# Output products of a pair gathered ahead of the next pair's K projection, copied by ScalarE and added by GpSimd; the convolution in two runs

### What is the reference?

```python
q, k, v = (split(t) for t in jnp.split(x @ w_qkv, 3, axis=-1))
ck = jnp.einsum('bhnti,hoit->bhno', kb, kc_w) + kc_b[None, :, None, :]   # kb = k + k_pos in blocks
cv = jnp.einsum('bhnti,hoit->bhno', vb, vc_w) + vc_b[None, :, None, :]   # vb = v + v_pos in blocks
...
comp = jnp.einsum('bhij,bhjd->bhid', cattn, cv)
local = local_attention(q, k, v)
out = (cw[..., 0:1] + cw[..., 1:2]) * local + cw[..., 2:3] * comp
attn = out.transpose(0, 2, 1, 3).reshape(b, n, H * DH) @ w_out
...
x = x + attn + ffn(xn)
```

### What does the change do?

In each of the pairs but the last, the four products `y(0)` to `y(3)` no longer stand at the pair's end: they are made at the beginning of the next pair, all together, after the small selection matmuls and ahead of `k0`, the first half of the K projection. For them ScalarE copies each bank into one of two SBUF buffers `y_s`, and GpSimd adds the buffer to `acc`; a new semaphore `y_added` keeps ScalarE from a buffer that GpSimd has not read. The last pair keeps its products at its end, with VectorE adding. The convolution's last 48 steps of t run in one piece ahead of `turn_probs(3)`, and VectorE reads their result (`conv_out`) earlier. Left out of the diff are the declaration of `y_added` and the moving of six small prologue tiles, which now share the space of the tile `c_p` and those behind it.

```diff
@@ -143,9 +146,8 @@
         w_abs = s_neg[:].rearrange("p a b c -> p (a b c)")
         
         g_f = [t[:, 512 * m:512 * m + 512] for t in (w_abs, v_T) for m in range(2)]
+        y_s = [sb(f"y_s{n}", [P, 512]) for n in range(2)]
         gate = sb("gate", [P, NP, 2, T, 2])
-        bn = sb("bn", [P, T, 6])
-        mv = sb("mv", [P, T, 2])
         ncol = sb("ncol", [P, T, 2])
         lsum = sb("lsum", [P, T, 2])
@@ -221,6 +224,9 @@
 
             def ordinal(self, name, items=PAIR_ITEMS):
                 return self.p * (RING_PER_PAIR // 2) + (RING0 // 2 + items.index(name) // 2 + 1)
+
+            def ahead(self):
+                return Pair(self.i - (self.s == 0), 1 - self.s)
 
         def ring_wait_free(pe, b, ordinal):
             pe.wait_ge(emptied[b], ordinal - 1)
@@ -411,6 +417,14 @@
                     pool.tensor_tensor(out=prob[:, b % 4, :, lo:KW], in0=prob[:, b % 4, :, lo:KW],
                                        in1=rloc[:, b].unsqueeze(2).broadcast_to([P, 2, KW - lo]), op=ALU.mult).then_inc(p_ready, 1)
 
+                def y_add(j):
+                    pool.wait_ge(emptied[j % 2], pr.ahead().ordinal(f"y{j}"))
+                    a = acc[:, 2 * j:2 * j + 2].rearrange("p b c -> p (b c)")
+                    pool.tensor_tensor(out=a, in0=a, in1=y_s[j % 2][:], op=ALU.add).then_inc(y_added, 1)
+
+                if pr.p:
+                    for j in range(4):
+                        y_add(j)
                 scale(0)
                 scale(1)
                 pool.wait_ge(outw_in[s], (i + 1) * 16)
@@ -588,9 +602,9 @@
                 pr = Pair(i, s)
                 p, nx = pr.p, pr.nxt
 
-                def item(name, fn):
+                def item(name, fn, pr=pr, items=PAIR_ITEMS if prep else LAST_ITEMS):
                     b = int(name[1]) % 2
-                    ring_wait_free(pe, b, pr.ordinal(name, PAIR_ITEMS if prep else LAST_ITEMS))
+                    ring_wait_free(pe, b, pr.ordinal(name, items))
                     fn(ring[b]).then_inc(filled[b], 1)
 
                 def turn_probs(step):
@@ -640,7 +654,7 @@
                               pc_T[:].rearrange("p (s b n) -> p b s n", s=2, b=T)[:, 4 * half:4 * half + 4],
                               start=(half == 1), stop=(half == 0), skip_group_check=True).then_inc(comp_done, 1)
 
-                def y(j):
+                def y(j, pr=pr, items=PAIR_ITEMS if prep else LAST_ITEMS):
                     half = j // 2
 
                     def f(ps):
@@ -650,9 +664,9 @@
                                 last = pe.matmul(ps[:, m * DIM:(m + 1) * DIM], x[:, half, c:c + P], w[:], start=(n == 0), stop=(n == 2))
                         return last
 
-                    pe.wait_ge(o_evac, p * 2 + (half + 1 + FREE_BANK))
-                    pe.wait_ge(ow_split, p * 2 + 2)
-                    item(f"y{j}", f)
+                    pe.wait_ge(o_evac, pr.p * 2 + (half + 1 + FREE_BANK))
+                    pe.wait_ge(ow_split, pr.p * 2 + 2)
+                    item(f"y{j}", f, pr, items)
 
                 pe.wait_ge(conv_evac, p + 1)
@@ -661,6 +675,9 @@
                               start=True, stop=True, skip_group_check=True)
                 pe.matmul(cv_ps, sel_v[:].rearrange("p a b -> p (a b)"), conv_s[:], start=True, stop=True,
                           skip_group_check=True).then_inc(sel_done, 1)
+                if p:
+                    for j in range(4):
+                        y(j, pr.ahead(), PAIR_ITEMS)
                 if prep:
                     pe.wait_ge(w_split, p * 4 + 8)
                     item("k0", project(1, 0))
@@ -702,17 +719,17 @@
                     sims(p + 1, nx, 0)
                 comp_out(0)
                 if prep:
-                    conv(nx, 16, 40)
+                    conv(nx, 16, CBS).then_inc(conv_done, 1)
                 turn_probs(3)
                 comp_out(1)
-                y(0)
-                y(1)
+                if not prep:
+                    y(0)
+                    y(1)
                 pv(2)
                 pv(3)
-                if prep:
-                    conv(nx, 40, CBS).then_inc(conv_done, 1)
-                y(2)
-                y(3)
+                if not prep:
+                    y(2)
+                    y(3)
 
             pe.wait_ge(consts, 4)
             for i in range(NP // 2 - 1):
@@ -856,6 +873,12 @@
                     act.wait_ge(pv_done, p * T + (4 * half + 4 + FREE_PV))
                     act.copy(o_h[:, half], p_o[:]).then_inc(oh_ready, 1)
 
+                def y_out(j):
+                    act.wait_ge(filled[j % 2], pr.ahead().ordinal(f"y{j}"))
+                    if (p - 1) * 4 + j > 1:
+                        act.wait_ge(y_added, (p - 1) * 4 + j - 1)
+                    act.copy(y_s[j % 2][:], ring[j % 2][:]).then_inc(emptied[j % 2], 1)
+
                 def built(n):
                     act.wait_ge(bd2_ready, p * 8 + 2 * n)
@@ -872,6 +895,9 @@
                         last = act.mul(q_T[pr.nxt][:, 512:1024], ring[1][:], SCALE)
                     last.then_inc(emptied[1], 1)
 
+                if p:
+                    for j in range(4):
+                        y_out(j)
                 if prep:
                     built(1)
                     evac("k0")
@@ -1193,14 +1219,17 @@
                 o_low(0)
                 if prep:
                     scores(p + 1, 1)
+                if prep:
+                    conv_out(p + 1, pr.nxt, pr.nxt_use)
                 turned_back(3)
-                y_add(0)
-                y_add(1)
+                if not prep:
+                    dve.wait_ge(y_added, p * 4)
+                    y_add(0)
+                    y_add(1)
                 o_low(1)
-                if prep:
-                    conv_out(p + 1, pr.nxt, pr.nxt_use)
-                y_add(2)
-                y_add(3)
+                if not prep:
+                    y_add(2)
+                    y_add(3)
                 assert c[0] == CCHAIN and l[0] == LCHAIN, (c, l)
 
             dve.wait_ge(pos_in, 16)
```

More of the change, by code:

```diff
@@ L115, in layer @@
         c_f = sb("c_f", [P, T, 2 * NB])
+        with ExitStack() as early:
+            ones = sb("ones", [P, P], at=early)
+            b2_r = sb("b2_r", [P, DIM], at=early)
+            bc_r = sb("bc_r", [P, 3 * H], at=early)
+            stat = sb("stat", [P, 8, T], at=early)
+            bn = sb("bn", [P, T, 6], at=early)
+            mv = sb("mv", [P, T, 2], at=early)
         c_p = sb("c_p", [P, T, 3, 2 * NB], F32R)
@@ L128, in layer @@
         sel_v = sb("sel_v", [P, 3, 32])
-        ones = sb("ones", [P, P])
         mask_l = sb("mask_l", [P, 2, KW])
@@ L134, in layer @@
         b1_c = sb("b1_c", [P, FT])
-        b2_r = sb("b2_r", [P, DIM])
-        bc_r = sb("bc_r", [P, 3 * H])
-        stat = sb("stat", [P, 8, T])
         wstat = sb("wstat", [P, 12])
@@ L198, in layer @@
         pv_done, o_evac = sem("pv_done"), sem("o_evac")
+        y_added = sem("y_added")
         comp_done, oh_ready, ow_split = sem("comp_done"), sem("oh_ready"), sem("ow_split")
@@ L1133, in row_scale, with y_add @@
                                       op=ALU.mult).then_inc(r_ready, n)
-                def y_add(j):
-                    dve.wait_ge(filled[j % 2], pr.ordinal(f"y{j}", PAIR_ITEMS if prep else LAST_ITEMS))
+                def y_add(j, pr=pr, items=PAIR_ITEMS if prep else LAST_ITEMS):
+                    dve.wait_ge(filled[j % 2], pr.ordinal(f"y{j}", items))
                     a = acc[:, 2 * j:2 * j + 2].rearrange("p b c -> p (b c)")
@@ L1195, in pair @@
                     scores(p + 1, 1)
-                turned_back(3)
-                y_add(0)
-                y_add(1)
-                o_low(1)
                 if prep:
                     conv_out(p + 1, pr.nxt, pr.nxt_use)
-                y_add(2)
-                y_add(3)
+                turned_back(3)
+                if not prep:
+                    dve.wait_ge(y_added, p * 4)
+                    y_add(0)
+                    y_add(1)
+                o_low(1)
+                if not prep:
+                    y_add(2)
+                    y_add(3)
                 assert c[0] == CCHAIN and l[0] == LCHAIN, (c, l)
```

### Where does the old version spend its time?

The page is one execution under the profiler, slowest core; times in us unless marked ns, Lnnn a source line. Parts: engine busy times, 40 slices in busy tenths (PEclk is TensorE's granted clock), DMA queues, the critical chain, the costliest instruction groups (busy, mean ns, idle before and its releaser), DMA issues.

```text
span 529.3 us, 21693 instructions
## 1 busy us (share of the span) xinstructions
PE 508.0 (96%) x9130; PEld 411.5 (78%) x9130; DVE 404.0 (76%) x1253; ACT 303.9 (57%) x864; POOL 199.0 (38%) x272
## 2 busy tenths in 40 slices
PE   6988998999999999999999999999999999999965
PEld 6876886878787878878887878787878878887745
DVE  6588868696878778786869696968778786869673
ACT  3766537466564838282837465564738382838471
POOL 4798013234241514233323334341515233333140
PEclk9898999999999999999999999999999999999998
DMA  8910626080816253452618090807153443600002
GB/s 290 383 68 4 279 103 286 3 358 5 317 46 269 95 210 152 155 209 102 262 32 332 4 358 5 347 16 286 77 223 141 163 201 105 258 13 3 2 2 80
DMA packets 18289, 82.68 MB, mean 156 GB/s; under 512 B 3728, under 2 KB 7056, under 8 KB 9744
## 3 DMA queue, kind: packets, MB, share of 16 engines
q1 hardware_dynamic: 18192, 81.29, 39.3%
HBM read 80.24 MB, written 1.05 MB: 154 GB/s over the span
## 4 chain that ended last, share of the span: by engine, by line
PE 90%; DVE 5%; issue 2%; ACT 1%; DMA 1%; POOL 0%; POOLq 0%; DVEq 0%; ACTq 0%
PE bank L462 26%; PE bank L480 11%; PE bank L616 10%; PE bank L650 10%; PE bank L501 9%; PE bank L606 7%; PE bank L582 3%; PE bank L639 3%; PE bank L471 2%; PE bank L553 2%; PE bank L671 2%; PE bank L628 2%; PE bank L677 1%; PE bank L535 1%; PE bank L662 1%
## 5 line engine op out<-in xcount | busy, mean ns | idle before, releaser
L411 POOL TENSOR_TENSOR prob_pad<-prob_pad,rloc 128x384 f32<-128x384 f32 (+1 forms) x128 | 99.7, 800 | 289.7 <-DVE rloc L1132 289.7
L836 ACT ACTIVATE prob_pad<-s_neg,ncol 128x192 f32<-128x192 f32 (+1 forms) x256 | 112.2, 440 | 14.1 <-DVE ncol L1061 12.5
L1003 DVE TENSOR_TENSOR kvb<-bank,pos_T 64x512 f32<-64x512 f32 x120 | 82.4, 687 | 2.8
L1061 DVE CUSTOM_DVE_ANT_0 s_neg<-bank,mask_l 128x192 f32<-128x192 f32 (+1 forms) x256 | 75.5, 346 | 7.8 <-PE bank L501 5.4
L462 PE MATMUL bank<-xr_h,pw_h 128*128 128x512 f32 x192 | 79.9, 416 | 0.0
L462 PE MATMUL bank<-xr_l,pw_h 128*128 128x512 f32 x192 | 75.2, 392 | 0.0
L462 PE MATMUL bank<-xr_h,pw_l 128*128 128x512 f32 x192 | 74.8, 390 | 0.0
L480 PEld LDWEIGHTS bank<-conv_w,kvb 128*32 128x32 f32 x4096 | 60.2, 111 | 14.9 <-issue 14.9
L480 PE MATMUL bank<-conv_w,kvb 128*32 128x64 f32 x4096 | 68.2, 221 | 1.5 <-issue 1.5
L1138 DVE TENSOR_TENSOR acc<-acc,bank 128x512 f32<-128x512 f32 x64 | 44.0, 687 | 20.9 <-PE bank L650 20.1
L852 ACT COPY turned_pt<-bank 128x512 f32<-128x512 f32 (+1 forms) x96 | 49.7, 554 | 12.9 <-PE bank L606 12.9
(11 more groups left out here) (166 smaller groups left out, 968.2 us busy)
## 6 DMA issues: line engine op xcount, KB each, us to landing
conv_w<-in_conv_dram SPq DMA_DIRECT2D x64, 1024.0 KB, 9.3
proj_w<-in_proj_dram SPq DMA_DIRECT2D x16, 384.0 KB, 3.8
raw<-in_w_dram SPq DMA_DIRECT2D x2, 1024.0 KB, 7.6
out_w<-in_L_attn_w_out_dram SPq DMA_DIRECT2D x16, 128.0 KB, 2.0
acc<-in_x_dram SPq DMA_DIRECT2D x4, 256.0 KB, 3.6
out_dram<-acc SPq DMA_DIRECT2D x4, 256.0 KB, 2.2
pos_T<-in_pos_dram SPq DMA_DIRECT2D x1, 960.0 KB, 19.6
conv_b<-in_bias_dram SPq DMA_DIRECT2D x16, 16.0 KB, 12.1
```

Of the source, the lines that this page charges most:

```text
L411: pool.tensor_tensor(out=prob[:, b % 4, :, lo:KW], in0=prob[:, b % 4, :, lo:KW], in1=rloc[:, b].unsqueeze(2).broadcast_to([P, 2, KW - lo]) ...
L836: act.activation(prob[:, b % 4, h, lo:KW], s_neg[:, b % 2, h, lo:KW], ACT.Exp, bias=ncol[:, b, h:h + 1], scale=-1.0, accum_out=lsum[:, b, ...
L1003: dve.tensor_tensor(out=kvb[r, :, c:c + NB // 2], in0=ps[r, :].rearrange("p (n t) -> p t n", t=CBS), in1=pos, op=ALU.add).then_inc(bd2_rea ...
L1061: ins = dve.tensor_tensor_reduce(out=s_neg[:, b % 2, h, lo:KW], in0=p_sim[h][:, (b % 2) * 256 + lo:(b % 2) * 256 + KW], in1=mask_l[:, 1 if ...
```

### How long did it take before?

| | |
|---|---|
| median of 3 runs | 532.4 us (528.93 to 532.57) |
| profiled execution, its own time | 531.07 us |
| span of that profile | 529.3 us |
| granted TensorE clock, mean | 0.989 |
| TensorE busy (PE) | 508.0 us, 96% |
| VectorE busy (DVE) | 404.0 us, 76% |
| ScalarE busy (ACT) | 303.9 us, 57% |
| GpSimd busy (POOL) | 199.0 us, 38% |
| chain that ended last | PE 90%, DVE 5%, issue 2%, ACT 1%, DMA 1% |

### Faster or slower?

Change in run time: +3.3%.

| | before | after |
|---|---|---|
| median | 532.3 us (528.93 to 532.57, 4 runs) | 549.2 us (547.32 to 550.14, 4 runs) |
| ratio to before | | 1.033 (95% interval 1.0297 to 1.0364) |
| profiled execution, its own time | 531.07 us | 549.74 us |
| span of the profile | 529.3 us | 548.0 us |
| granted TensorE clock, mean | 0.989 | 0.987 |

The page of the changed kernel, a line of its first part and the group of GpSimd's additions; under it, from the groups of 100 to 500 us, ScalarE's cast that the earlier trace rows shows of before.

What follows compares the result with a forecast made beforehand. The prediction took TensorE to bound the kernel: waits of 0.75 us a pair (11 us over 15 pairs) less savings of 0.5 us (about 8 us) made about 3 us slower. It forecast 534.5 us, range 526 to 543.

Steps and rivals of the forecast that it cites:

- TensorE bounds the kernel, and only its waits count: Where the change acts, TensorE is 96% busy with 90% of the chain; moving additions off VectorE gains nothing by itself.
- Savings where one kind of work of TensorE follows another: At a pair's end, fewer changes of work and one convolution start less save 0.5 us a pair, about 8 us.
- one start of the convolution less: In each pair the convolution starts one time less, each start costing about 0.25 us of wait.
- two changes of work less: Two of six changes of work at a pair's end vanish; one took 0.21 us against 0.12 between matmuls.
- the forecast's list: Work that ends a pair before the change: products, value matmuls, convolution, products, selection, K projection.
- Waits of four products on two banks: Four back-to-back products make TensorE wait for banks, at the third product and K: 0.75 us a pair, 11 us over 15.
- the larger part on GpSimd's addition: The third copy waits for GpSimd's first addition (1.39 us), so TensorE waits about 0.6 us for K's bank.
- Scaling by GpSimd stays hidden: GpSimd's scaling, behind its four additions, ends about 5 us after K begins; the turn needing it starts at 7.5.
- Net 0.25 us a pair: Waits of 0.75 us less savings of 0.5 us a pair, written as about 3 us slower in all.
- a longer convolution is only a saving: The convolution in one longer run saves a start, about 0.25 us of wait; no cost was counted for it.
- the way to 525 us: TensorE runs the longer convolution and unbroken products with more saved at seams, while copies and additions keep pace: 525 us.

### Why was the prediction wrong, and where it was right?

The forecast was 534.5 us, within 526 to 543; the time was 549.2 us. Main cause of the miss: TensorE ran out of instructions in the convolution's long run, and the sum had no term for that. The holes take 0.95 us more a pair than before, 13.3 us over 14 pairs, and another 1.6 us in the convolution of the first pair, which lies ahead of these; the forecast missed by 14.7 us.

- **TensorE bounds the kernel, and only its waits count.** Right. Its matmuls are the same 9130, 60 additions of 0.69 us taken off VectorE gave no time back, and the loss is in gaps between TensorE's instructions, but for 1.7 us at a lower clock.
- **Savings where one kind of work of TensorE follows another, put at 0.5 us a pair.** Right in size, in part by luck: the forecast laid it on one start of the convolution less (0.25 us) and on two changes of work less. In a pair without a hole the convolution's 48 steps took 2.82 us for 3.02, the third turn 0.64 for 0.81, the value matmuls 1.79 for 1.90, with small changes elsewhere; together about 0.5 us. The turn stands in both kernels and was not on the forecast's list.
- **Waits of four products on two banks, put at 0.75 us a pair.** Right in size: from their first matmul to what follows them the four took 3.83 us for 3.14, 0.7 us more, 0.21 of it ahead of the third product and most of the rest ahead of K. The forecast laid the larger part on GpSimd's addition; with VectorE adding straight from the banks the same stretch took 3.78 us, so GpSimd's addition is not needed for the wait: either way of emptying two banks, one of which is filled every 0.7 us, kept TensorE waiting. Four products in a row with more banks or more buffers were not run.
- **Scaling by GpSimd stays hidden.** Right: GpSimd's four additions ended well ahead of the first turn, and from 100 to 500 us TensorE never waited for scaled probabilities.
- **Net 0.25 us a pair.** 0.21 us in a pair without a hole (28.45 for 28.24), but 1.28 us in the mean (29.56 for 28.28). The forecast's own terms, 0.75 less 0.5 us over 15 pairs, make 3.8 us, where it wrote about 3 and added 2.1 to the 532.4 us of before; that slip is small beside the miss.
- **The step that failed: a longer convolution is only a saving.** The forecast counted one start less, and even named a longer run as the way to 525 us. The run is 192 matmuls of 64 columns and as many weight loads with nothing slow among them, and goes through 256 instructions in about 1.9 us. In most pairs it, or the turn right behind it, stopped for 0.5 to 1.5 us, at one point of a grid of 256 instructions, and inside the run it went on 1.25 to 1.41 us after the last packet of instructions had landed, 2.6 to 3.5 us after it had entered the block. The grid was shown by 64 instructions more in the prologue: a hole that stood behind 185 rows came behind 153, and others moved by the same 32 rows. With the run broken into two pieces by the third turn and half of the value matmuls, its result read that much later and nothing else changed, the holes went and the kernel took 540.7 us, a ratio of 1.022 to before, in place of 1.033. In the kernel before, the long run alone brought holes behind the same number of rows, 0.94 us a pair in the mean, with every product in its old place.

The Trainium skill, "Runtime: NRT & Kernel Launch", section "Instruction fetch mechanics", says that instructions come in 16 KiB blocks of 256, and that crossing a block boundary is mostly hidden. The trace agrees on the block (72 packets of 16,384 bytes for 18,260 instructions of TensorE), and on "hidden" for the kernel before, whose pairs lost 0.04 us in the mean; in the long run it was not hidden (0.99 us a pair), and there the measurement decides.

Why the time is what it is, then: of 1.28 us a pair, 0.68 come from the products gathered on two banks and 0.48 net from the long run, which saved about half a microsecond by its fewer breaks and lost 0.95 to the supply of instructions. The other 0.12 are 3.4 us of one pair at a granted clock of 0.50. What set that off is open: two other runs with holes up to 1.6 us, the one with 64 instructions more in the prologue and the one in which VectorE adds, had no such stretch among their pairs. In the timed runs the two parts are known less well: the difference of the ratios with and without the long run is 1.1%, about 6 us of the 17, while runs of the two kernels at the same mean granted clock of 0.987 lie 8.3 to 9.0 us apart (549.74 against 540.70 and 541.41), and the profiles make it 7.9 us.

### What carries over to other kernels?

Count instructions as well as time: a long row of small matmuls, each with its weight load, can outrun the supply of instructions, and slower work between pieces of it (here value matmuls, products, turns) pays for the refill. A wait put down to "issue" in the middle of a homogeneous run, at a place that shifts from one repetition to the next by a fixed number of rows, is the sign; compare it with the packets of the instruction queue. And work that was spread between others may be hiding a wait or lending a bank time: before gathering it, ask how soon each bank is wanted again, whoever empties it.

### What did the runs show of the hardware?

The refill of instructions: in the long run, holes of 0.5 to 1.5 us ended 1.25 to 1.41 us after the end of a 16,384-byte packet that itself took 0.9 to 1.4 us, and beside seven of the nine packets no other transfer ran. The packet started 0.24 to 1.14 us after TensorE had entered the block before it, so a block came 2.6 to 3.5 us after the one before, and the run needs only 1.9 us for its 256 instructions. In pieces of 96 rows among slower work, a turn, a group of scores, the compressed output and 96 rows, 258 matmuls and weight loads, took 3.2 us, and TensorE hardly waited: 0.04 us a pair before.

GpSimd's additions held up VectorE. Groups of VectorE from 100 to 500 us, before:

```profile
L1154 DVE CAST cv_bd<-cv_f 96x128 fp32r<-96x128 f32 x14 | 3.1, 223 | 0.5
L1155 DVE TENSOR_TENSOR cv_bd<-cv_f,cv_bd 32x128 fp32r<-32x128 f32 x14 | 4.0, 282 | 0.5
```

and the same two of the changed kernel, which now run beside the additions:

```profile
L1181 DVE TENSOR_TENSOR cv_bd<-cv_f,cv_bd 32x128 fp32r<-32x128 f32 x14 | 17.7, 1261 | 0.5
L1180 DVE CAST cv_bd<-cv_f 96x128 fp32r<-96x128 f32 x14 | 16.9, 1206 | 0.5
```

0.22 us (the cast) and 0.28 us (the addition) became 1.21 and 1.26, about the length of one of GpSimd's additions (1.30 us). With those taken out, VectorE adding in their place and all else as changed, the two took 0.22 and 0.28 us again. They lie where TensorE did not wait for VectorE, so the changed kernel did not pay for it; with the selection moved behind the products, and the convolution broken, it did: TensorE then waited 1.2 us a pair for `cs_T`. The busy time counts such stretches: these two groups grew by 27.5 us, which is two thirds of the 41 us that the additions had taken, and why VectorE stayed at 404 us. The Trainium skill, "GPSIMD Engine Reference", section "Key points", says that GpSimd shares its SBUF interfaces with VectorE and contends with operations of two SBUF inputs or in a two-port mode. The rows agree: VectorE's addition has two SBUF inputs and stretched, while its additions for `kvb`, which read a PSUM bank and one SBUF tile, kept their 0.69 us, also the 27 that ran for most of their time beside GpSimd's additions. Which mode the cast ran in, no row here shows.
